# A mixture-of-experts stage: router operands in PSUM, down products 4 chunks behind, chunk 12 partly on VectorE

## The chip, the cores and the metric

One Trainium2 chip, 8 cores. Each pair of cores computes one of four sequences of 256 tokens (width 256); the cores of a pair do the same work up to the last attention stage and then a half of it each. Nothing is exchanged between cores. The metric is the device time in microseconds of the slowest core.

## The reference, cut to what matters

Six stages, each added to x: half of a gated mixture (called moe[0] in the kernel), attention with rotary positions, the mixture again with the same weights (moe[1]), a low-rank expert layer, attention with landmarks, the low-rank layer again. The change touches the two mixture stages and the LayerNorm of the second.

```python
x = x + 0.5 * ffn(layernorm(x)); x = x + attn(layernorm(x)); x = x + 0.5 * ffn(layernorm(x)); ...

def ffn(xt):                      # xt: 256 tokens x 256
    scores = sigmoid(xt @ gate_w.T)                      # 16 experts in 4 groups
    # the 2 groups with the largest maximum stay, the rest is set to 0;
    # of these the 4 best experts; ties go to the lower index
    combine = their scores / sum, 0 elsewhere            # tokens x 16
    h1, h3 = xt @ W1[e].T, xt @ W3[e].T                  # 176 hidden units an expert
    y = sum over e of (silu(h1) * h3 * combine[:, e]) @ W2[e].T
    z = (silu(xt @ Ws1.T) * (xt @ Ws3.T)) @ Ws2.T        # shared expert, 352 units
    return y + z
```

## The kernel before, in words

The hidden units of shared and routed experts are one dimension, cut into CH = 25 chunks of 128; the first SC = 3 hold the shared expert. Every weight and every activation goes into the products as two bf16 parts, high and low, and a product is three: high by high, high by low, low by high.

**Weights** (moe[0] only). SyncE issues x, the identity with small constants, and then the 25 chunks of 128x768 f32 (up, gate and down weights) into a ring of 10 stages. For each chunk ScalarE casts the high part (L1331), GpSimd subtracts the low part in three operations of 128x256 (L1317). Chunk 1 (BY_VECTOR) is split on VectorE instead (`split_high`, `split_low`, L1348 and L1352). The parts stay in SBUF for moe[1]. A stage is free again when its low part is made.

**TensorE** (`moe_tensor`) runs in a written order: LayerNorm transposes, `add_x` (x times 2 into the two banks that gather the result, L489), chunk 0 with the router's logits in its middle (L496), then for each c `up(c)` (12 products, L501) and, from c = LAG on, `down(c - LAG)` (6 products, L536). `up(c)` needs c's two low parts and `h_free` of chunk c - 4, as four PSUM banks hold h1 and h3. At c = COMB_AT = 8 the router's result `comb` is transposed into PSUM (L555). `down(c)` needs `glo(c)`.

**VectorE and ScalarE.** For chunk n ScalarE makes silu(h1) (L453); VectorE `gated(n)`, silu times h3 (L335, L337), which frees the PSUM bank; for routed chunks `combined(n)` multiplies by the transposed router weights (L342); ScalarE `high(n)` casts to bf16 (L462); VectorE `gated_low(n)` subtracts (L349), and that is glo. `gated` and `silu` run AHEAD = 4 chunks ahead of `combined`. LAG is COMB_AT - SC + 1 = 6. ScalarE's casts of weights are placed between: `silu(k)` is followed by the cast of chunk k + 5, and the cast of chunk 4 stands ahead of silu(0).

**The router** (`routing`) is a chain of small VectorE operations over 128x32 numbers, all in SBUF, each waiting for the one before (`link`), with the first `gated` and `gated_low` placed by hand between them. Ties are counted by a running sum in four shifted additions (L408). GpSimd reads SBUF all the while in moe[0]; in moe[1] it has nothing to do.

**LayerNorm** of moe[1]: VectorE takes mean and variance of the attention output in PSUM, GpSimd the power -1/2 (L268), VectorE makes (x - mean) times root (L248), TensorE transposes (L285), ScalarE copies x (L299) and then casts the transposed x to its high part (L444).

Of the kernel before, what the change touches and what calls it, by code (L numbers as in the profile page):

```python
# [21 lines left out]
AX = mybir.AxisListType.X  # L22

NCORES = 8
P = 128
# [48 lines left out]
CF_N = _cols(CF, [("ident", P), ("minus_half", NT), ("half", NT), ("lt4", NGRP * NGRP), ("ones", P), ("lt8", LE * LE), ("not_before", 2 * P),  # L74
# [47 lines left out]
def build(nc, x_in, gate_in, wall_in, wmisc_in, cf_in, cb_in, out):  # L122
    with ExitStack() as ctx:
# [27 lines left out]
        run = slots("run", 3, NT * (8 + E))  # L151
# [56 lines left out]
        ident2_set, ln_var, ln_root, wq_scaled, dve_steps = (sem(n) for n in ("ident2_set", "ln_var", "ln_root", "wq_scaled", "dve_steps"))  # L208
        link = Steps(nc.vector, dve_steps)

        def is_split(eng, c, part=3):

            if c == BY_VECTOR:
                eng.wait_ge(vector_split, 1)
            else:
                eng.wait_ge(w_lo_done, 3 * (c - (c > BY_VECTOR)) + part)
# [6 lines left out]
        ident2 = sb("ident2", P)[:, :]  # L223
        var_eps, rstd, half_root, root_own = (lnt[:, k * NT:(k + 1) * NT] for k in (0, 1, 4, 5))
# [40 lines left out]
        def ln_pool(pool, S, n=NT):  # L265

            pool.wait_ge(ln_var, S.place + 1)
            nc.gpsimd.tensor_tensor(rstd[:, 0:n], var_eps[:, 0:n], c_("minus_half")[:, 0:n], ALU.pow).then_inc(ln_root, 1)  # L268
# [46 lines left out]
        def moe_vector(dve, S, src, ready, order=range(NT), split_high=lambda: None, split_low=lambda: None):  # L315
            ln_vector(dve, S, src, ready, order=order)
            split_high()

            for n, k in enumerate((1, 0)):
# [3 lines left out]
                nc.vector.tensor_copy(tile(xTf, k, SEQ), moe_psT[k][:, 0:SEQ]).then_inc(S["xtf"], 1)  # L323
            for k in range(KT):
# [4 lines left out]
            split_low()  # L329

# [20 lines left out]
            routing(dve, S, gated, gated_low)  # L351
            dve.wait_ge(S["combT"], 1)
            for n in range(SC, CH):
# [3 lines left out]
                if n + AHEAD < CH:  # L357
                    gated(n + AHEAD)
# [8 lines left out]
        def routing(dve, S, gated, gated_low):  # L367
# [5 lines left out]
            col = [rsmall[:, k * NT * E:(k + 1) * NT * E] for k in range(6)]  # L373
            gmax, grank = col[0][:, 0:NT * NGRP], col[0][:, NT * NGRP:2 * NT * NGRP]
            gm3 = gmax.rearrange("p (t g) -> p t g", g=NGRP)
            link(nc.vector.tensor_reduce(gmax, sc4, axis=AX, op=ALU.max))
            shape = [P, NT, NGRP, NGRP]
            other, own = gm3.unsqueeze(2).broadcast_to(shape), gm3.unsqueeze(3).broadcast_to(shape)
            equal_, above_, a = (r[:, 0:NT * NGRP * NGRP].rearrange("p (t e j) -> p t e j", t=NT, j=NGRP) for r in run)
            lower = c_("lt4").rearrange("p (e j) -> p e j", j=NGRP).unsqueeze(1).broadcast_to(shape)  # L380
            link.free(nc.vector.tensor_tensor(above_, other, own, ALU.is_gt))
            link(nc.vector.tensor_tensor(equal_, other, own, ALU.is_equal))
            link(nc.vector.tensor_tensor(a, equal_, lower, ALU.mult))
            link(nc.vector.tensor_tensor(a, a, above_, ALU.add))
            link(nc.vector.tensor_reduce(grank, a, axis=AX, op=ALU.add))
            te = lambda c: c.rearrange("p (t e) -> p t e", e=E)
            masked, above, equal, wts = col[1], col[2], col[3], col[4]
            rank4 = grank.rearrange("p (t g) -> p t g", g=NGRP).unsqueeze(3).broadcast_to([P, NT, NGRP, E // NGRP])
# [3 lines left out]
            top = col[5][:, 0:NT * 8]  # L392
            for t in range(NT):
                link.free(nc.vector.max(top[:, 8 * t:8 * t + 8], masked[:, t * E:(t + 1) * E]))
            link.wait()
            fourth = top.rearrange("p (t k) -> p t k", k=8)[:, :, TOPK - 1:TOPK].broadcast_to([P, NT, E])
            ties = [r.rearrange("p (t e) -> p t e", t=NT) for r in run[0:2]]
            for r in ties:
                link.free(nc.vector.memset(r[:, :, 0:8], 0.0))
            link.free(nc.vector.tensor_tensor(te(above), te(masked), fourth, ALU.is_gt))  # L400
            link.free(nc.vector.tensor_tensor(te(equal), te(masked), fourth, ALU.is_equal))
            link(nc.vector.tensor_tensor(ties[0][:, :, 8:], te(masked), fourth, ALU.is_equal))
            gated_low(0)
            left, wsum = col[0][:, 0:NT], col[0][:, NT:2 * NT]
            link.free(nc.vector.tensor_reduce(left, te(above), axis=AX, op=ALU.add))
            for k in range(4):
                src, dst = ties[k % 2], ties[(k + 1) % 2]
# [1048 lines left out]
```

## Time and profile before

| | |
|---|---|
| median of the runs shown | 206.88 us (206.46 to 225.86) |
| profiled execution | 206.99 us |
| its span, slowest core (core 2) | 205.2 us |
| spans of the eight cores | 203.0 to 205.2 us |
| busy: TensorE, VectorE, ScalarE, GpSimd | 183.0, 140.0, 104.9, 63.6 us |
| first mixture stage, core 2 | 0 to 66.0 us, attention from there to 103.8 |
| second mixture stage, core 2 | up to 158.1 us |

Times of the views are microseconds from the first instruction of the core, durations beside them. What an operation waited for stands in brackets behind it, with the idle time of its engine; the name there is the releaser that came last by the profile, which need not be the one that mattered. Matmuls overlap, so their spacing counts, not their durations. PE is TensorE, PEld its weight load, DVE VectorE, ACT ScalarE, POOL GpSimd, SPq the queue of SyncE.

### The profile page before, as it was taken

What the parts mean: (1) busy time and instruction counts of PE and PEld (TensorE: products, weight loads), DVE (VectorE), ACT (ScalarE), POOL (GpSimd) and SP (SyncE); (2) the same over time, 40 slices, a digit from 0 to 9 for tenths busy, and PEclk for the clock granted to TensorE, in tenths of its full rate; (3) what the DMA queues carried; (4) which work ended last, traced back from release to release, by engine and by line L of the source; (5) the groups of instructions that cost most, each with busy time, mean ns of one, the idle gap of its engine ahead of it and who ended that gap; (6) DMA issues with size and microseconds to landing.
All of it is one profiled execution on the core that took longest, in us unless ns stands there. A gap on an engine that the chain in (4) does not pass through costs nothing.

```text
span 205.2 us, 4247 instructions; the slowest of 8 cores (203.0 to 205.2 us)
## 1 busy us (share of the span) xinstructions
PE 183.0 (89%) x1597; PEld 139.1 (68%) x1597; DVE 140.0 (68%) x382; ACT 104.9 (51%) x245; POOL 63.6 (31%) x95
## 2 busy tenths in 40 slices
PE   7694699999999999897999999999999988898782
PEld 2372588888886354676649898888886646457540
DVE  1678979766768588998256936554658578978652
ACT  2366929776535168998145424233345103659410
POOL 0579999999960105000010000000000104710010
PEclk9999999999999999999699999999999999999998
DMA  5999977699000000000000000000000000000000
GB/s 104 275 290 335 357 238 170 187 280 308 32 0 3 0 0 2 3 0 3 0 0 5 0 3 0 3 0 0 5 0 0 3 0 0 0 0 3 5 0 26
DMA packets 4772, 13.55 MB, mean 66 GB/s; under 512 B 656, under 2 KB 1296, under 8 KB 4624
## 3 DMA queue, kind: packets, MB, share of 16 engines
q1 hardware_dynamic: 4752, 13.28, 21.8%
q8 instruction: 13, 0.21, 0.4%
q14 instruction: 7, 0.06, 0.1%
HBM read 13.14 MB, written 0.13 MB: 65 GB/s over the span
## 4 chain that ended last, share of the span: by engine, by line
PE 60%; DVE 16%; ACT 8%; POOL 5%; DMA 5%; issue 3%; SPq 2%; DVEq 0%; ACTq 0%
PE pp L501 28%; PE pp L536 14%; DMA scratch<-in_wall 5%; POOL w_lo L1317 5%; ACT scratch L700 3%; PE pp L275 2%; ACT scratch L709 2%; DVE scratch L666 2%; PE pp L821 2%; PE pp L952 2%; DVE nmax L660 1%; PE pp L766 1%; DVE stats L234 1%; PE pp L736 1%; DVE xn L250 1%
## 5 line engine op out<-in xcount | busy, mean ns | idle before, releaser
L501 PE MATMUL pp<-xT_hi,w_hi 128*128 128x256 bf16 x200 | 53.9, 273 | 5.2 <-POOL w_lo L1317 5.0
L501 PE MATMUL pp<-xT_hi,w_lo 128*128 128x256 bf16 x200 | 54.0, 273 | 0.3 <-POOL w_lo L1317 0.3
L501 PE MATMUL pp<-xT_lo,w_hi 128*128 128x256 bf16 x200 | 53.5, 272 | 0.0
L1317 POOL TENSOR_TENSOR w_lo<-scratch,w_hi 128x256 bf16<-128x256 f32 x72 | 50.0, 731 | 2.9 <-ACT w_hi L1331 2.8
L268 POOL TENSOR_TENSOR lnt<-lnt,cf 128x2 f32<-128x2 f32 (+1 forms) x6 | 4.1, 690 | 117.9 <-DVE lnt L240 117.9
L453 ACT ACTIVATE silu<-pp 128x256 f32<-128x256 f32 x50 | 18.8, 381 | 35.0 <-PE pp L501 34.9
L337 DVE TENSOR_TENSOR QKT<-silu,pp 128x256 f32<-128x256 f32 x44 | 18.4, 419 | 22.5 <-ACT silu L453 21.9
L536 PE MATMUL pp<-w_hi,ghi 128*128 128x256 bf16 x100 | 27.2, 272 | 0.8 <-DVE glo L349 0.8
L536 PE MATMUL pp<-w_hi,glo 128*128 128x256 bf16 x100 | 27.2, 272 | 0.0
L536 PE MATMUL pp<-w_lo,ghi 128*128 128x256 bf16 x100 | 27.2, 272 | 0.0
L349 DVE TENSOR_TENSOR glo<-g,ghi 128x256 bf16<-128x256 f32 x50 | 26.7, 535 | 0.4
L462 ACT ACTIVATE ghi<-g 128x256 bf16<-128x256 f32 x50 | 20.5, 411 | 10.4 <-DVE g L342 7.0
L501 PEld LDWEIGHTS pp<-xT_hi,w_hi 128*128 128x128 bf16 x200 | 19.3, 98 | 9.6 <-POOL w_lo L1317 6.0
L1331 ACT ACTIVATE w_hi<-scratch 128x768 bf16<-128x768 f32 x24 | 20.0, 836 | 3.4 <-DMA scratch<-in_wall 3.4
L501 PEld LDWEIGHTS pp<-xT_hi,w_lo 128*128 128x128 bf16 x200 | 19.6, 98 | 2.8 <-POOL w_lo L1317 0.5
L501 PEld LDWEIGHTS pp<-xT_lo,w_hi 128*128 128x128 bf16 x200 | 19.6, 99 | 2.2
L342 DVE TENSOR_TENSOR g<-QKT,pp 128x256 f32<-128x256 f32 x44 | 18.2, 415 | 4.0 <-PE pp L555 4.0
L700 ACT ACTIVATE scratch<-pp,nmax 128x256 f32<-128x256 f32 (+1 forms) x48 | 17.6, 493 | 3.0 <-DVE nmax L660 3.0
L275 PE MATMUL pp<-w_hi 128*128 128x512 bf16 x71 | 18.1, 379 | 0.0
L660 DVE TENSOR_REDUCE nmax<-pp 128x4 f32<-128x1024 f32 (+1 forms) x12 | 12.4, 1040 | 2.8 <-PE pp L766 2.6
L779 PE MATMUL pp<-cf,scratch 128*128 128x128 f32 x80 | 12.0, 278 | 1.6 <-DVE scratch L666 1.5
L666 DVE TENSOR_TENSOR scratch<-pp,scratch 128x512 bf16<-128x512 f32 x20 | 13.0, 684 | 0.4 <-ACT scratch L709 0.2
(186 smaller groups left out, 289.3 us busy)
## 6 DMA issues: line engine op xcount, KB each, us to landing
scratch<-in_wall SPq DMA_DIRECT2D x25, 384.0 KB, 6.7
wm<-in_wmisc SPq DMA_DIRECT2D x1, 2312.0 KB, 14.1
cf<-in_const_f SPq DMA_DIRECT2D x1, 353.0 KB, 6.1
x<-in_x SPq DMA_DIRECT2D x2, 128.0 KB, 3.0
cb<-in_const_bf SPq DMA_DIRECT2D x1, 224.0 KB, 6.9
out<-x_own SPq DMA_DIRECT2D x1, 128.0 KB, 1.7
cf<-in_const_f SPq DMA_DIRECT2D x1, 74.0 KB, 3.7
gate<-in_gate SPq DMA_DIRECT2D x1, 16.0 KB, 4.5
```

Of the source, the lines that this page charges most:

```text
L275: nc.tensor.matmul(ps, src[:, 0:P], src[:, P:P + 512], start=True, stop=True)
L337: nc.vector.tensor_tensor(u_s[n % (2 * SLOTS)], silu_s[n % SLOTS], h3(n), ALU.mult).then_inc(S["h_free"], 1)
L342: nc.vector.tensor_tensor(g_s[n % SLOTS], u_s[n % (2 * SLOTS)], psC, ALU.mult).then_inc(S["g"], 1)
L349: nc.vector.tensor_tensor(glo_s[s], g_s[n % SLOTS], ghi_s[s], ALU.subtract).then_inc(S["glo"], 1)
L453: nc.scalar.activation(silu_s[n % SLOTS], h1(n), ACT.Silu).then_inc(S["silu"], 1)
L462: nc.scalar.activation(ghi_s[n % G_SLOTS], g_s[n % SLOTS], ACT.Copy).then_inc(S["ghi"], 1)
L501: return nc.tensor.matmul((h1(c), h3(c))[m], w[:, at], xs[:, k * SEQ:(k + 1) * SEQ], start=first, stop=last, skip_group_check=(c == 0))
L536: mm = nc.tensor.matmul(psY[q], tile(g[s], q, P), w[:, at], start=(S is moe[1] and c == n == 0), stop=(c == CH - 1 and n == 2), skip_group ...
L666: nc.vector.tensor_tensor(PT_lo[m % 4], psPT[m % 3], PT_hi[m % 4], ALU.subtract).then_inc(S["PT_lo"], 1)
L700: e = nc.scalar.activation(Pr[q][:, (2 * a + c) * nk:(2 * a + c + 1) * nk], psS[q][:, a * 512 + c * nk:a * 512 + (c + 1) * nk], ACT.Exp, b ...
L1317: nc.gpsimd.tensor_tensor(w_lo[:, at], tile(w_stage[c % STAGES], m), w_hi[:, at], ALU.subtract).then_inc(w_lo_done, 1)
L1331: nc.scalar.activation(w_hi[:, c * CW:(c + 1) * CW], w_stage[c % STAGES], ACT.Copy).then_inc(w_hi_done, 1)
```

## The change

- The router keeps every second operand or result in PSUM, in free columns of the logits' bank: group maxima, ranks, the fourth best, sums. The group maxima are also made once in SBUF. The running sum of four additions becomes one reduce over an overlapping view. `gated_low(1)` and `gated(4)` move behind `comb`.
- In moe[0], AHEAD is 3 (moe[1]: 4), COMB_AT 6 (8), and down runs 4 chunks behind (6), but the first three downs stand behind up(3), up(4) and up(5).
- VectorE makes the low part of chunk 12 in one operation, between `gated(10)` and `combined(8)`; GpSimd skips it.
- The identity, small constants and the gate's weights are loaded over ScalarE's queue, no longer between SyncE's loads. The powers' exponents are set by GpSimd (`powers`), not loaded.
- In moe[0], `add_x` stands ahead of the transposes, three products of zeros in its old place, and VectorE's cast of chunk 1 behind its two copies.
- In moe[1], LayerNorm only centres; the root comes in through the transposing product, with a diagonal matrix of roots in place of the identity. ScalarE's copies of x go behind the casts.

```diff
-AHEAD = 4
-COMB_AT = 8
-LAG = COMB_AT - SC + 1
+LOW_BY_VECTOR = 12
+WARM_WEIGHTS = 3
+AHEAD = 3, 4
+COMB_AT = 6, 8
+LAG = 4, 6
...
                 for q in range(n):
+                    part = xn[:, q * D + k * P:q * D + (k + 1) * P]
...
-                    tp = nc.tensor.transpose(tile(psT[k], q, P), xn[:, q * D + k * P:q * D + (k + 1) * P], ident)
+                    if S is moe[1]:
+                        pe.wait_ge(S["xn"], NT + q + 1)
+                        tp = nc.tensor.matmul(tile(psT[k], q, P), part, root_diagonal[q], start=True, stop=True,
+                                              skip_group_check=True)
+                    else:
+                        tp = nc.tensor.transpose(tile(psT[k], q, P), part, ident)
...
+            def later_low(c):
+                at = slice(c * CW, (c + 1) * CW)
+                dve.wait_ge(w_hi_done, c)
+                nc.vector.tensor_tensor(w_lo[:, at], w_stage[c % STAGES], w_hi[:, at], ALU.subtract).then_inc(vector_split, 1)
...
-                if n + AHEAD < CH:
-                    gated(n + AHEAD)
+                if n + ahead < CH:
+                    gated(n + ahead)
+                if S is moe[0] and n == LOW_BY_VECTOR - 5:
+                    later_low(LOW_BY_VECTOR)
...
+            gmax_ps, grank_ps, top_ps = (psG[:, 256 + k * 16:256 + k * 16 + n] for k, n in enumerate((NT * NGRP, NT * NGRP, NT * 8)))
+            equal_ps, above_ps, rank_ps, wsum_ps = (psG[:, 320 + k * NT * E:320 + k * NT * E + n]
+                                                    for k, n in enumerate((NT * E, NT * E, NT * E, NT)))
...
-            for k in range(4):
-                src, dst = ties[k % 2], ties[(k + 1) % 2]
-                link(nc.vector.tensor_tensor(dst[:, :, 8:], src[:, :, 8:], src[:, :, 8 - 2 ** k:8 + E - 2 ** k], ALU.add))
-                if k % 2:
-                    gated(1 + k // 2)
+            link.free(nc.vector.tensor_reduce(left, te(above_ps), axis=AX, op=ALU.add))
+            link.free(nc.vector.tensor_reduce(te(rank_ps), ending_here, axis=AX, op=ALU.add))
+            link.wait()
+            gated(1)
...
-            gated_low(1)
-            link(nc.vector.tensor_tensor(wts, wts, above, ALU.add))
-            link(nc.vector.tensor_tensor(wts, wts, score[:, :], ALU.mult))
+            link(nc.vector.tensor_tensor(equal_ps, wts_low, above_ps, ALU.add))
+            link(nc.vector.tensor_tensor(wts, equal_ps, score[:, :], ALU.mult))
+            gated(2)
...
+                if S is moe[0] and SC <= c < 2 * SC:
+                    down(c - SC)
+                if c == COMB_AT[moe.index(S)]:
...
-                if c >= LAG:
-                    down(c - LAG)
-            for c in range(CH - LAG, CH):
+                if c >= lag and not (S is moe[0] and c - lag < SC):
+                    down(c - lag)
+            for c in range(CH - lag, CH):
                 down(c)
...
-            sp.dma_start(cf[:, 0:FIRST], cf_in[:, 0:FIRST]).then_inc(ld_ident, 16)
...
-                if c == 0:
-                    sp.dma_start(gate[:, :], gate_in).then_inc(ld_gate, 16)
...
+                if c == LOW_BY_VECTOR:
+                    continue
...
+            nc.scalar.dma_start(cf[:, 0:FIRST], cf_in[:, 0:FIRST]).then_inc(ld_ident, 16)
+            nc.scalar.dma_start(gate[:, :], gate_in).then_inc(ld_gate, 16)
```

## Rows read from the trace of the kernel before

**Rows 1.** List of cores: span, and mean granted TensorE clock

```profile
core 2: 205.2 us, clock 0.988
...
core 7: 204.6 us, clock 0.998
```

**Rows 2.** Chain of waits, core 2: start us, duration us, what

```profile
17.82 7.96 POOL w_lo L1317 x12
25.79 1.47 PE pp L501 x12
27.26 0.66 PE pp L536 x6
...
59.58 1.32 PE pp L501 x12
```

**Rows 3.** Timeline of TensorE, core 2, at up(5): start, duration, operation, idle before

```profile
20.58 0.27 PE L501 MATMUL pp<-xT_hi,w_hi 128*128 128x256 bf16 x1 [1.90 <-POOL w_lo L1317]
```

**Rows 4.** Timeline of VectorE, core 2, first mixture stage, beside GpSimd

```profile
16.14 0.42 DVE L335 TENSOR_TENSOR g<-silu,pp 128x256 f32<-128x256 f32 x1 [0.39 <-ACT silu L453]
...
20.01 0.42 DVE L335 TENSOR_TENSOR g<-silu,pp 128x256 f32<-128x256 f32 x1
...
21.88 1.23 DVE L413 SCALAR_TENSOR_TENSOR rsmall<-run,rsmall 128x16 f32<-128x16 f32 x2
...
25.23 0.42 DVE L337 TENSOR_TENSOR QKT<-silu,pp 128x256 f32<-128x256 f32 x1
```

**Rows 5.** Timeline of VectorE, core 2, the same steps in the second mixture stage

```profile
111.12 0.42 DVE L335 TENSOR_TENSOR g<-silu,pp 128x256 f32<-128x256 f32 x1 [0.35 <-ACT silu L453]
...
112.64 0.41 DVE L408 TENSOR_TENSOR run<-run 128x32 f32<-128x32 f32 x2
...
114.40 0.38 DVE L413 SCALAR_TENSOR_TENSOR rsmall<-run,rsmall 128x16 f32<-128x16 f32 x2
...
116.70 0.42 DVE L425 TENSOR_TENSOR comb<-rsmall 128x256 f32<-128x256 f32 x1
```

**Rows 6.** Timeline of SyncE's queue, core 2, issues of the first weight chunks

```profile
2.10 0.43 SPq L1299 DMA_DIRECT2D scratch<-in_wall  x1
...
3.04 29.37 SPq L1299 DMA_DIRECT2D scratch<-in_wall  x21
```

**Rows 7.** Timelines of ScalarE and GpSimd, core 2, first mixture stage

```profile
14.92 0.84 ACT L1331 ACTIVATE w_hi<-scratch 128x768 bf16<-128x768 f32 x1 [0.79 <-DMA scratch<-in_wall]
15.67 0.64 ACT L453 ACTIVATE silu<-pp 128x256 f32<-128x256 f32 x2
...
15.84 43.72 POOL L1317 TENSOR_TENSOR w_lo<-scratch,w_hi 128x256 bf16<-128x256 f32 x63 [0.59 <-ACT w_hi L1331]
```

**Rows 8.** Line L349, core 2 (duration ns min/median/max); timeline of the tail behind up(24)

```profile
L349 DVE TENSOR_TENSOR glo<-g,ghi x50: 417/419/947, 17.9 to 156.7; 128x256 bf16<-128x256 f32 x50
...
61.34 0.42 DVE L337 TENSOR_TENSOR QKT<-silu,pp 128x256 f32<-128x256 f32 x1 [0.88 <-ACT silu L453]
...
62.01 0.42 DVE L349 TENSOR_TENSOR glo<-g,ghi 128x256 bf16<-128x256 f32 x1
...
62.57 0.27 PE L536 MATMUL pp<-w_hi,ghi 128*128 128x256 bf16 x1 [0.38 <-DVE glo L349]
```

**Rows 9.** Nearest rows of two new operations: 128x768 subtraction; reduce of 512 elements (chain)

```profile
10.63 0.94 DVE L1352 TENSOR_TENSOR w_lo<-scratch,w_hi 128x768 bf16<-128x768 f32 x1
...
77.55 0.69 DVE nmax L660
```

**Rows 10.** Timelines of VectorE and TensorE, core 2, LayerNorm of the second mixture stage

```profile
105.09 0.99 DVE L248 TENSOR_SCALAR xn<-pp,mv,lnt 128x256 f32<-128x256 f32 x2 [0.84 <-POOL lnt L268]
...
107.11 0.39 PE L501 MATMUL pp<-xT_hi,w_hi 128*128 128x256 bf16 x2 [0.20 <-ACT xT_hi L444]
```

**Rows 11.** Chain of waits, and timeline of ScalarE, of core 7

```profile
26.35 1.47 PE pp L501 x12
...
15.20 0.64 ACT L453 ACTIVATE silu<-pp 128x256 f32<-128x256 f32 x2
```

More of the change, by code:

```diff
@@ L315, in moe_vector @@
         def moe_vector(dve, S, src, ready, order=range(NT), split_high=lambda: None, split_low=lambda: None):
-            ln_vector(dve, S, src, ready, order=order)
-            split_high()
+            ln_vector(dve, S, src, ready, order=order, normalise=S is moe[0])
+            if S is moe[1]:
+                root_ready(dve, S)
+                for q in range(NT):
+                    nc.vector.tensor_scalar(root_diagonal[q], ident, root_of(q), None, ALU.mult).then_inc(S["xn"], 1)
             for n, k in enumerate((1, 0)):
@@ L349, in gated_low @@
                 nc.vector.tensor_tensor(glo_s[s], g_s[n % SLOTS], ghi_s[s], ALU.subtract).then_inc(S["glo"], 1)
-            routing(dve, S, gated, gated_low)
+            ahead = AHEAD[moe.index(S)]
+            routing(dve, S, gated, gated_low, ahead)
             dve.wait_ge(S["combT"], 1)
@@ L365, in moe_vector, with routing @@
                 nc.vector.scalar_tensor_tensor(tile(x, q), psY[q], 0.5, tile(x, q), ALU.mult, ALU.add).then_inc(S["x_new"], 1)
-        def routing(dve, S, gated, gated_low):
+        def routing(dve, S, gated, gated_low, ahead):
             dve.wait_ge(S["score"], 1)
@@ L372, in routing @@
             sc4 = score[:, :].rearrange("p (t g e) -> p t g e", g=NGRP, e=E // NGRP)
[L373 to L376, printed above, removed]
+            te = lambda c: c.rearrange("p (t e) -> p t e", e=E)
+            masked, wts, wts_low = (rsmall[:, k * NT * E:(k + 1) * NT * E] for k in range(3))
@@ L377, in routing @@
+            link(nc.vector.tensor_reduce(gmax_ps, sc4, axis=AX, op=ALU.max))
             shape = [P, NT, NGRP, NGRP]
-            other, own = gm3.unsqueeze(2).broadcast_to(shape), gm3.unsqueeze(3).broadcast_to(shape)
-            equal_, above_, a = (r[:, 0:NT * NGRP * NGRP].rearrange("p (t e j) -> p t e j", t=NT, j=NGRP) for r in run)
+            other = gmax_ps.rearrange("p (t g) -> p t g", g=NGRP).unsqueeze(2).broadcast_to(shape)
+            own = gmax.rearrange("p (t g) -> p t g", g=NGRP).unsqueeze(3).broadcast_to(shape)
@@ L384, in routing @@
[L384 to L388, printed above, removed]
+            link.free(nc.vector.tensor_tensor(equal_, other, own, ALU.is_equal))
+            link(nc.vector.tensor_tensor(before_[:, :, :, 0], other, own, ALU.is_gt))
@@ L425, in routing @@
             nc.vector.tensor_tensor(c4, te(wts).unsqueeze(3).broadcast_to(shape),
-                                    wsum.unsqueeze(2).unsqueeze(3).broadcast_to(shape), ALU.mult).then_inc(S["comb"], 1)
+                                    wsum_ps.unsqueeze(2).unsqueeze(3).broadcast_to(shape), ALU.mult).then_inc(S["comb"], 1)
+            gated_low(1)
+            gated(4)
             gated_low(2)
-            for n in range(5, SC + AHEAD):
+            for n in range(5, SC + ahead):
                 gated(n)
         def moe_scalar(act, S, split):
+            ahead = AHEAD[moe.index(S)]
             nc.scalar.preload_act_table(ACT.Sigmoid)
@@ L436, in moe_scalar @@
                 nc.scalar.activation(ident2, ident, ACT.Copy, scale=2.0).then_inc(ident2_set, 1)
-            else:
-                take_x(act, S, NT, rope, [(tile(x, q), rope_core.psP[q]) for q in range(NT)])
             split(range(0, 1))
@@ L444, in moe_scalar @@
                 nc.scalar.activation(tile(xT_hi, k, SEQ), moe_psT[k][:, 0:SEQ], ACT.Copy).then_inc(S["xhi"], 1)
+            if S is moe[1]:
+                take_x(act, S, NT, rope, [(tile(x, q), rope_core.psP[q]) for q in range(NT)])
             split(range(1, EARLY))
@@ L471, in moe_scalar @@
                 split_for(n)
-            for n in range(SC + 1, SC + AHEAD):
+            for n in range(SC + 1, SC + ahead):
                 silu(n)
@@ L475, in moe_scalar @@
             for n in range(SC, CH):
-                if n + AHEAD < CH:
-                    silu(n + AHEAD)
+                if n + ahead < CH:
+                    silu(n + ahead)
                 high(n)
-                split_for(n + AHEAD - 1)
+                split_for(n + ahead - 1)
         def moe_tensor(pe, S):
-            ln_tensor(pe, S, moe_psT)
+            lag = LAG[moe.index(S)]
             def add_x():
+                for q in range(NT):
+                    pe.wait_ge(ld_x[q], 16)
                 pe.wait_ge(ident2_set, 1)
@@ L489, in add_x @@
                     nc.tensor.matmul(psY[q], ident2, tile(x, q), start=True, stop=False, skip_group_check=True)
+            if S is moe[0]:
+                add_x()
+            ln_tensor(pe, S, moe_psT)
             def logits():
```

71 lines of the change are left out of this document (38 added, 33 removed).

## The prediction

> **What bounds the kernel now.** I read the list of cores first. Core 2 ends last at 205.2 us, core 7 at 204.6 [rows 1]; the profiled execution took 206.99, so 1.8 lie around the span, and the median of the runs shown is 206.88. Core 2's mean clock is 0.988, core 7's 0.998 [rows 1]: 0.01 x 205 = 2.1 us of clock lost more, of which some fell into waits. I take 1.4 of core 2's span for that, as chance, and keep it out of the terms.
>
> Second, the chain of waits. From chunk 7 of the first mixture stage (moe[0]) TensorE runs without a gap: up(7) starts at 25.79, up(24) at 59.58 [rows 2]. Taking off the comb transposes (0.22) and the pipe fill (0.16), a chunk is (33.79 - 0.38) / 17 = 1.965 us: 1.31 for the 12 up products, 0.655 for the 6 of down. Before that TensorE waits much. The chain names GpSimd's w_lo as the reason [rows 2], and so does the wait ahead of up(5) at 20.58 [rows 3]. I don't believe it: GpSimd does 12 subtractions in 7.96 us from 17.82 (chunks 5 to 8, 0.663 each) [rows 2], so the two parts up(7) needs were there by 17.82 + 8 x 0.663 = 23.1. The code also has up(c) wait for h_free of gated(c-4), and VectorE finishes gated(1) and gated(3), started at 20.01 and 25.23, just before up(5) and up(7) start [rows 3, 4]. So the router's chain on VectorE is the bound there. It is slow because its small steps wait for GpSimd: the pair of L413 takes 1.23 us beside GpSimd and 0.38 in the second stage, where GpSimd is idle [rows 4, 5]. From gated(0) to gated(3) is 25.23 - 16.14 = 9.1 us; in the second stage the same piece up to comb's start is 5.6 [rows 4, 5].
>
> **The change, part by part** (on core 2).
>
> *DMA issue.* SyncE issues chunk 0 at 2.10 and chunk 1 at 3.04, 0.47 a slot [rows 6]. With the constants and the gate on ScalarE's queue, chunk 0 is issued 0.47 earlier, all later ones 0.94. silu(0) (15.67) stands behind the cast of chunk 4, which waited for its transfer until 14.92 [rows 7]. The earlier issue is worth between 0 (bandwidth alone sets the landing) and 0.94; I take 0.7, as the transfers are a steady stream that starts earlier. gated(0) then starts at 16.14 - 0.7 = 15.4. The shorter chain ahead of it gives nothing: gated(0) waited for silu(0) anyway [rows 4].
>
> *Router with PSUM operands.* A VectorE operation with one operand in PSUM doesn't wait for GpSimd in this trace: the gated products take 0.42 at every place [rows 4, 5, 8]. So the new chain is the second stage's, edited: from gated(0) at 111.12 to comb's end at 116.70 + 0.34 is 5.92 [rows 5]. Off: four scan steps (two pairs of 0.41, with gaps 0.89), the second equality (0.1), gated_low(1) and gated(4), moved behind comb (0.34 each). On: one reduce over 32 x 16 = 512 elements; the nearest row is the 512-element reduce of 0.69 [rows 9], I take 0.65. That gives 4.9; gated_low(1) behind it 0.42. Both gated_low's have two operands in SBUF; L349 takes 0.42 to 0.95 over the run [rows 8]: +0.2 each, 0 to 0.53. Sum 5.8, between 5.3 and 6.4 with the reduce. glo(1) is ready at 15.4 + 5.8 = 21.2.
>
> *down(0) to down(2) right behind up(3) to up(5).* down(1) now waits for glo(1), and everything behind it in TensorE's order too. From the end of an L349 to the product is 0.14 (62.01 + 0.42 to 62.57) [rows 8], so down(1) starts at 21.35. down(0), which waits for glo(0) near 17.2, and up(4) are done by 19.3, inside this wait. Then down(1), up(5), down(2), up(6) and the comb transposes: 2 x 0.655 + 2 x 1.31 + 0.22 = 4.15, and up(7) starts at 25.5 instead of 25.79, with two downs and the transposes (1.53) done that before came later. **Gain 1.8** (0.9 to 2.6).
>
> *What 4 behind costs.* Let E be the end of up(c). In the tail E is 59.58 + 1.31 = 60.89 [rows 2]; gated starts at 61.34 (E + 0.45), the combined product a third later (E + 0.79), gated_low at 62.01 (E + 1.12) [rows 8]. With the distance of 6 this glo is needed one whole chunk later; with 4 behind and 3 ahead it is glo(c-3), needed by down(c-3) at E + 1.965. It is ready at E + 1.12 + (0.42 to 0.95) + 0.14 = E + 1.68 to 2.21. Uncontended it holds; contended it is up to 0.25 late. GpSimd's operations come every 43.72 / 63 = 0.694, three in 2.08 [rows 7], so against a chunk of 1.965 the wait for the running one grows by 0.115 a chunk and then falls back. Now a late glo delays TensorE, and the pair settles where each chunk lasts 2.08: TensorE locks to GpSimd, **0.115 a chunk**. From about chunk 9 to GpSimd's end near TensorE's chunk 21, 9 to 13 chunks: **1.0 lost**, 0 to 1.5. The first one, down(3) behind the comb transposes: combined(3) at +0.42, gated, combined(4), glo(3) at +1.42 to 2.0, +0.14, against a need at +0.22 + 1.31: **0.5 lost**, 0.1 to 0.7.
>
> *Chunk 12 on VectorE.* A 128x768 subtraction took 0.94 [rows 9]; it stands between gated(10) and combined(8), ahead of gated_low(7). glo(7) is ready at E + 0.79 + 0.86 (to the next start) + 0.33 + (0.42 to 0.95) + 0.14 = E + 2.54 to 3.07, with the wait for GpSimd 0.53 more, against E + 1.965: **1.0 lost once**, 0.5 to 1.6. GpSimd ends 2.08 earlier, which buys nothing: TensorE never waited for it past 23.1.
>
> *Tail.* Behind up(24) five downs instead of seven; the work is only moved, and counted in the 1.8. Waiting: down(21) needs glo(21) at E + 1.68, and TensorE is there at E + 0.66: 1.02, against 0.38 before [rows 8]. **0.65 lost.**
>
> *add_x ahead of the transposes, three warming products, VectorE's cast behind the copies.* They lie in a stretch where TensorE waits for x, w_lo(0) and chunk 3; nothing of it reaches gated(0). 0; if up(0) were the bound, 0.3 gain.
>
> *LayerNorm of the second stage.* The centred x now doesn't wait for GpSimd's power: the two operations of 0.99 start a microsecond before 105.09 [rows 10], and behind the power only two scalings of half their width stand, about 0.5 (estimated from the 0.99). ScalarE's two copies of x go behind xT_hi. up(0) started at 107.11 [rows 10]: **gain 0.5**, 0 to 0.9. The rest of the second stage has no wait of TensorE on the router; 0.
>
> Sum on core 2: -1.8 + 1.0 + 0.5 + 1.0 + 0.65 - 0.5 = +0.85. Core 7 starts up(7) at 26.35, with silu(0) at 15.20 [rows 11]. By the same steps its new up(7) is 15.67 - 15.20 = 0.47 earlier than core 2's, at 25.05, so it gains 1.3 + 1.53 = 2.8 where core 2 gains 1.8: 204.6 + 0.85 - 1.0 = 204.45. Core 2 without its 1.4 is 203.8 + 0.85 = 204.65. Before, the slowest without that chance was core 7's 204.6. The slowest core stays where it was: 0.05 on 206.99 or on the median of 206.88, between which I take **206.9**.
>
> **The rivals.**
> (a) *The waits of the short distance hide in each other*: no lock, chunk 12 in a lull (0.5), the first wait 0.1, issue worth 0.94. Then 1.8 + 0.24 - 0.5 - 0.1 - 0.65 + 0.5 = 1.3 gained on core 2 where the forecast loses 0.85: 206.9 - 2.15 = 204.8. For it: VectorE still idles in each chunk, 0.88 ahead of gated(24) [rows 8]. Against: that idling lies ahead of gated, not behind it.
> (b) *The early issue starts everything sooner*: silu(0) comes 2.9 us earlier, 2.2 more than I take, on top of (a): 204.8 - 2.2 = 202.6. Against: the casts follow the transfers [rows 7].
> (c) *The lock at a higher price*: GpSimd loses each glo's 0.34 in full while TensorE is locked to it, so that three of its operations last 3 x 0.663 + 0.34 = 2.33 and each chunk costs 2.33 - 1.965 = 0.365. Its place is down(c-3) behind up(c+1), it decides wherever a glo is ready later than E + 1.965, and over 11 chunks it is 4.0 instead of 1.0: 206.9 + 3.0 = 209.9. Against it: GpSimd's 0.694 an operation over 63, glo's among them [rows 7]. With my price and the upper ends (1.5, 0.7, 1.6) the time is 206.9 + 0.5 + 0.2 + 0.6 = 208.2. The Trainium skill ("SBUF — State Buffer", Who interferes with whom) states the rule behind the high price: of a GpSimd operation and a VectorE operation with two SBUF inputs, the one that comes second blocks for the whole instruction of the other. By that rule the time would be the 209.9; 0.694 speaks against it.
> (d) *The PSUM operands don't keep VectorE clear of GpSimd*: the chain stays at 9 us, down(1) starts 3.5 later: 210.5, and above 211 with (c). Against: the 0.42 rows.
>
> **How the numbers follow.** Forecast 206.9: 0.56, own range 205.9 to 208.3. (a) 0.25, (b) 0.06, (c) 0.08, (d) 0.05. The range for 8 in 10 leaves out (b), half of (c) and (d): 204.2 to 209.2. Two per cent, 4.1 us, is about what a measurement of this kernel can tell from no change: faster only with (b) and little of (a), 0.07; slower with (d) together with (c), 0.05; 0.88 between.
>
> **What would show it.** Right: the router's two-operand steps near 0.2 beside GpSimd; TensorE waiting some 2 us for glo(1) ahead of down(1); the pitch of chunks 9 to 21 near 2.08; one gap near 1 us ahead of down(7); first stage's end within 1 us of before. Wrong: a pitch of 1.965 throughout, a later or earlier gated(0) by over 1 us, or GpSimd slowed by the chunk-12 subtraction so that up(24) waits for w_lo.

## The result and the profile after

The changed kernel takes 209.66 us (median of 4 runs, 209.31 to 209.97), 1.0129 times the kernel before (95% interval 1.0098 to 1.016): 2.8 us slower, clear of no change though less than 2%, and above my range of 204.2 to 209.2. The profiled execution took 209.74. Ratios are formed from the fast executions alone, as the cores of a die are now and then some per cent slower whatever the kernel (the 225.86 among the runs before).

List of cores of the changed kernel, as in [rows 1]:

```profile
core 2: 207.9 us, clock 0.978
...
core 6: 207.6 us, clock 0.992
```

For comparing kernels I use means over the eight cores of the profiled execution, because the landing of the weights differs from core to core; each is of one execution. "Stage" is the time from the start of silu(0) to the first LayerNorm statistics of the attention stage, "LN" from the last statistics to up(1) in the second mixture stage, "to end" from those statistics to the end of the span (it holds LN).

| us, mean of 8 cores | first cast | silu(0) | stage | attention | LN | to end | span |
|---|---|---|---|---|---|---|---|
| before | 6.90 | 14.80 | 50.77 | 36.29 | 6.04 | 101.90 | 203.76 |
| after | 7.56 | 15.16 | 52.51 | 36.52 | 6.40 | 102.65 | 206.84 |

Of the 3.08 us more in the mean span, 1.74 lie in the stage, 0.75 behind the last statistics (0.36 of them in LN), 0.36 ahead of silu(0) and 0.23 in attention.

The chain of waits of the changed kernel, core 2, answers to [rows 2] (start, duration, what):

```profile
16.05 0.42 DVE g L356
...
18.85 0.39 DVE rsmall L438 x2
...
20.49 0.42 DVE QKT L358
...
21.24 0.34 DVE glo L370
21.72 0.81 PE pp L568 x6
...
27.15 0.46 DVE glo L370
27.75 0.81 PE pp L568 x6
...
34.83 0.98 DVE w_lo L350
36.14 0.49 DVE glo L370
36.77 0.82 PE pp L568 x6
37.58 1.31 PE pp L533 x12
...
41.73 1.31 PE pp L533 x12
43.04 0.76 PE pp L568 x6
43.80 1.31 PE pp L533 x12
...
58.31 1.31 PE pp L533 x12
...
62.24 1.32 PE pp L533 x12
```

Three things are to be seen. First, the router works as intended: from gated(0) at 16.05 to gated(3) at 20.49 are 4.4 us, where they were 9.1 [rows 4]; the pair of L438 takes 0.39 where that of L413 took 1.23 [rows 4]. Some of that is work taken out of the chain; in the second stage, where GpSimd is idle, the same piece is 4.49 before (from 111.12 [rows 5]) and 4.30 after. So on core 2 the old chain lost 4.6 us beside GpSimd, and the new one loses 0.1. The ends of these pieces in VectorE's timelines, core 2, the kernel before and then the changed one:

```profile
115.61 0.42 DVE L337 TENSOR_TENSOR QKT<-silu,pp 128x256 f32<-128x256 f32 x1
```

```profile
113.57 0.42 DVE L356 TENSOR_TENSOR g<-silu,pp 128x256 f32<-128x256 f32 x1 [0.44 <-ACT silu L480]
...
117.87 0.42 DVE L358 TENSOR_TENSOR QKT<-silu,pp 128x256 f32<-128x256 f32 x1
```

Second, TensorE now waits by name for glo (L370) at down(1), down(3) and down(7). Third, from 41.73 to 58.31 lie eight chunks of 2.07 us instead of 1.965, and nothing in the chain names a reason: each step there is TensorE on TensorE, the down group a little longer (0.76 for 0.66).

VectorE's timeline of the same stretch points to the reason. The changed kernel, core 2:

```profile
46.23 0.76 DVE L370 TENSOR_TENSOR glo<-g,ghi 128x256 bf16<-128x256 f32 x1
47.64 0.42 DVE L358 TENSOR_TENSOR QKT<-silu,pp 128x256 f32<-128x256 f32 x1 [0.65 <-ACT silu L480]
...
48.31 0.76 DVE L370 TENSOR_TENSOR glo<-g,ghi 128x256 bf16<-128x256 f32 x1
```

and the kernel before, core 2:

```profile
46.29 0.86 DVE L349 TENSOR_TENSOR glo<-g,ghi 128x256 bf16<-128x256 f32 x1
...
48.25 0.42 DVE L349 TENSOR_TENSOR glo<-g,ghi 128x256 bf16<-128x256 f32 x1
```

Before, glo took 0.86 in one chunk and 0.42 in the next: it met GpSimd's operations at a drifting phase, and nobody waited for it. Afterwards it takes 0.75 or 0.76 in every chunk from 44 to 57 us. The three engines have locked to one period, 2.07 us, the time of GpSimd's three subtractions. GpSimd's own operations in this stretch (duration ns min/median/max), changed kernel, core 2:

```profile
L1352 POOL TENSOR_TENSOR w_lo<-scratch,w_hi x12: 666/669/851, 44.0 to 51.6; 128x256 bf16<-128x256 f32 x12
```

From start to start two of three take 0.63 and the third, on which the glo falls, 0.81. So GpSimd alone would need 1.89 us a chunk, less than TensorE's 1.965; it is the glo itself, at 0.18, that makes its period longer than TensorE's. The mean of 0.694 [rows 7] hides this. On all eight cores the pitch of these chunks is 2.07 on the mean.

LayerNorm of the second mixture stage, changed kernel, core 2, VectorE and then TensorE (answers to [rows 10]):

```profile
106.17 0.48 DVE L256 TENSOR_SCALAR xn<-pp,mv 128x256 f32<-128x256 f32 x1
106.57 0.16 DVE L246 TENSOR_SCALAR lnt<-mv 128x2 f32<-128x2 f32 x1
...
107.56 0.48 DVE L332 TENSOR_SCALAR root_diagonal<-cf,lnt 128x128 f32<-128x128 f32 x2 [0.46 <-POOL lnt L274]
```

```profile
108.00 1.13 PE L294 MATMUL pp<-root_diagonal,xn 128*128 128x128 f32 x8 [0.24 <-DVE root_diagonal L332]
```

In the kernel before the same place of TensorE's timeline was:

```profile
105.68 1.00 PE L285 MATMUL pp<-cf,xn 128*128 128x128 f32 x4
```

The f32 product with root_diagonal is eight instructions for the transposes' four, and the variance (L246) now stands behind the first centring (L256), so that GpSimd's power starts later. From the last statistics it starts after 1.39 us instead of 1.00; the products start 0.47 behind its end instead of 0.63; up(1) starts 3.82 behind the first of them instead of 3.69. That is the 0.36, and it is the same on all eight cores.

### The profile page after: what moved, and what is told of

The parts are those of the page before. It is cut to its first block, busy times and chain, and to the rows that moved or that the text cites. A ratio compares the mean times of both kernels' runs of the same rounds, so it can differ in the third digit from the quotient of the medians.

```text
span 207.9 us, 4252 instructions; the slowest of 8 cores (205.8 to 207.9 us)
## 1 busy us (share of the span) xinstructions
PE 186.1 (89%) x1604; PEld 140.1 (67%) x1604; DVE 135.1 (65%) x375; ACT 104.9 (50%) x245; POOL 62.2 (30%) x94
## 4 chain that ended last, share of the span: by engine, by line
PE 60%; DVE 20%; ACT 9%; DMA 5%; issue 4%; SPq 1%; POOL 0%; DVEq 0%; ACTq 0%
PE pp L533 27%; PE pp L568 15%; DMA scratch<-in_wall 5%; ACT scratch L734 2%; PE pp L281 2%; ACT scratch L743 2%; DVE scratch L700 2%; PE pp L855 2%; PE pp L986 2%; DVE nmax L694 1%; DVE xn L256 1%; PE pp L800 1%; DVE stats L240 1%; PE pp L770 1%; DVE glo L370 1%
## 5 line engine op out<-in xcount | busy, mean ns | idle before, releaser
L533 PE MATMUL pp<-xT_lo,w_hi 128*128 128x256 bf16 x200 | 54.3, 277 | 0.0
L1352 POOL TENSOR_TENSOR w_lo<-scratch,w_hi 128x256 bf16<-128x256 f32 x69 | 48.4, 739 | 3.4 <-ACT w_hi L1366 3.4
L274 POOL TENSOR_TENSOR lnt<-lnt 128x2 f32<-128x2 f32 (+1 forms) x6 | 4.1, 691 | 121.0 <-DVE lnt L246 121.0
L370 DVE TENSOR_TENSOR glo<-g,ghi 128x256 bf16<-128x256 f32 x50 | 25.7, 513 | 0.4
L568 PEld LDWEIGHTS pp<-w_hi,ghi 128*128 128x128 bf16 x100 | 9.7, 97 | 9.9 <-issue 6.4
```

Of the source, the lines that this page charges most:

```text
L370: nc.vector.tensor_tensor(glo_s[s], g_s[n % SLOTS], ghi_s[s], ALU.subtract).then_inc(S["glo"], 1)
L533: return nc.tensor.matmul((h1(c), h3(c))[m], w[:, at], xs[:, k * SEQ:(k + 1) * SEQ], start=first, stop=last, skip_group_check=(c == 0))
L568: mm = nc.tensor.matmul(psY[q], tile(g[s], q, P), w[:, at], start=(S is moe[1] and c == n == 0), stop=(c == CH - 1 and n == 2), skip_group ...
L1352: nc.gpsimd.tensor_tensor(w_lo[:, at], tile(w_stage[c % STAGES], m), w_hi[:, at], ALU.subtract).then_inc(w_lo_done, 1)
```

## The experiments

The theory after this reading is called A where a text doesn't define it otherwise: the distance of 4 with its three early downs makes TensorE wait for glo in three places, and this outweighs what the router gains. Its rivals were the other parts: the loads, LayerNorm, the chunk-12 subtraction. All kernels are edits of the changed one, except the one called router only.

**The distance back to 6** (AHEAD 4, COMB_AT 8, LAG 6, no early downs, the chunk-12 subtraction one turn earlier; the rest stays; of the edit the three constants are shown).

```
-AHEAD = 3, 4
-COMB_AT = 6, 8
-LAG = 4, 6
+AHEAD = 4, 4
+COMB_AT = 8, 8
+LAG = 6, 6
...
```

> The changed kernel with the old distances in the first mixture stage: AHEAD 4, COMB_AT 8, LAG 6, no early downs (the chunk-12 subtraction moved one turn earlier, behind gated(10) as before); all else of the change stays. Theory A (the short distance eats what the router gains): the wait ahead of down(1), the one behind the comb transposes (0.6), the lock to GpSimd (1.2), the chunk-12 wait (1.1) and the longer tail wait (0.65) go; the stage becomes bound by GpSimd's w_lo early and runs at 1.965 a chunk late; its end comes 3 to 4.5 us earlier than in the changed kernel, time 205.5 to 206.5. Theory B (the loss is the later landing of the weights and the second LayerNorm, the distance is neutral): within 0.5 of the changed kernel, 209.2 to 210.

Measured 206.17 us, ratio to before 0.9946 (0.9917 to 0.9975); stage 48.50. The short distance, with the early downs and the smaller AHEAD and COMB_AT that belong to it, costs 4.0 of stage time, and without it the change is a small gain, clear of no change but less than 2%. It is the main cause of the slower stage.

**GpSimd makes chunk 12 again.** `LOW_BY_VECTOR = 99`.

> The changed kernel with chunk 12 wholly on GpSimd again. Theory A: the wait ahead of down(7) falls from about 0.7 to at most 0.2, but the pitch of 2.07 a chunk stays, and lasts one chunk longer since GpSimd ends 2.08 later: 0.5 to 0.9 less, 208.8 to 209.2. Theory B: no difference, 209.7. Rival C (GpSimd was the bound and the relief was needed): up(24) waits for w_lo, 210.5 to 211.5.

Measured 209.39, ratio 1.0099 (1.0064 to 1.0134), which the time alone doesn't tell from the changed kernel; stage 51.77, 0.74 less. The wait ahead of down(7) is gone and the 2.07 pitch runs from 32.24 to 59.14 (core 3): 13 chunks locked.

**LayerNorm as before** (transposes, roots on VectorE, ScalarE's copies first).

> The changed kernel with the old LayerNorm of the second mixture stage (root in the centring, transposes with the identity, x copied first). The prediction's step said the new one gains 0.5: then 210.2. The trace after shows eight transposing products in 1.13 us where four took their time before, and up(1) 6.39 behind the second statistics instead of 6.04: then 0.35 less, 209.3.

Measured 209.74, ratio 1.0121 (1.0064 to 1.0177): by time, nothing; the four times lie between 208.58 and 210.74, too far apart to show 0.7. By cores, LN is 6.04 or 6.05 on all eight and "to end" 101.96: 0.7 won back. The mean span of that execution is 206.07, 0.77 less, though silu(0) came 0.33 later, at 15.49.

**The loads back on SyncE's queue** (constants, gate).

> The changed kernel with the identity, constants and gate loaded on SyncE's queue in the old places. The prediction's step (earlier issue worth 0.7): silu(0) 0.7 later on the mean of the cores, 210.3. Rival (a second queue interleaves and delays the weights, as the trace after suggests with ScalarE's first cast later on five of eight cores): mean silu(0) from 15.2 back to 14.8, 209.3. If it is only chance of the landing: 209.7 and a mean within 0.2.

Measured 209.74, ratio 1.0116 (1.0074 to 1.0159); silu(0) 15.02, first cast 7.33, stage 52.40. Undoing the early issue cost nothing, so it had won nothing. By itself this run doesn't tell a loss from chance (0.14 in silu(0)).

**Router only**: the kernel before with nothing but the new `routing`.

> The kernel before with the new router alone (PSUM operands, one windowed reduce), nothing else of the change. Theory A: up(7) no longer waits for gated(3) and starts with its w_lo near 23, some 2.5 us earlier; but GpSimd, which then makes the low part of all 24 chunks at 2.08 each, becomes the bound at the end: up(24) starts when its w_lo is there, only 0.3 to 0.7 earlier than before. First stage's end minus silu(0) 50.1 to 50.5 (before 50.8 on the mean of the cores), time 0.3 to 0.7 below before. Theory B (the router's chain was the only bound): the whole 2.3 us of the run with distance 6 are won here too, ratio 0.988.

Measured 206.76, ratio 0.9977 (0.9953 to 1.0002); stage 50.21. Chain of waits, core 2:

```profile
11.28 11.96 POOL w_lo L1319 x17
23.28 1.48 PE pp L503 x12
...
46.22 1.44 PE pp L503 x12
...
48.31 1.48 PE pp L503 x12
...
50.45 1.45 PE pp L503 x12
```

The time isn't told from that of the kernel before. up(7) starts at 23.28 instead of 25.79, as the faster chain promises. But 2.5 us won there give 0.56 in the stage: now TensorE has caught up with GpSimd, every up from 33.50 on waits for its low part (1.44 to 1.48 for 1.31), and the chunk takes 2.10 to 2.14. The bound moved from the router to GpSimd. That makes the relief of GpSimd by chunk 12 worth something: with both (distance 6 above) the stage is 48.50. How much of the 1.7 between them is chunk 12's is not shown, as no kernel takes it alone.

**Distance 4, early downs put back in line** (down(0) to down(2) behind up(4) to up(6)).

```
-                if S is moe[0] and SC <= c < 2 * SC:
-                    down(c - SC)
...
-                if c >= lag and not (S is moe[0] and c - lag < SC):
+                if c >= lag:
```

> The changed kernel, still 4 behind, but down(0) to down(2) in turn behind up(4) to up(6) instead of up(3) to up(5). Theory A (TensorE idles ahead of down(1) for glo(1)): up(5) now fits into that wait, 1.3 us less, the rest as in the changed kernel: first stage's end minus silu(0) 51.2, time 208.3. Rival: another wait takes its place, 209.5.

Measured 208.31, ratio 1.0069 (1.0046 to 1.0093); stage 50.73, 1.78 less than the changed kernel. The early downs put up(5), which could have run, behind the wait for glo(1): 1.31. And with down(2) in line behind the comb transposes, up(7) and down(3) stand 0.66 later, so that glo(3) is there in time: on no core does TensorE wait over 0.3 ahead of down(3), where it waited 0.4 to 0.5 on all eight. The lock and the wait of chunk 12 stay. Chain of waits, core 2:

```profile
22.15 0.82 PE pp L568 x6
...
26.46 0.65 PE pp L568 x6
```

**GpSimd writes zeros instead of subtracting** (the low parts of the weights of all chunks but 1 and 12 are left out of the result).

```
-                    nc.gpsimd.tensor_tensor(w_lo[:, at], tile(w_stage[c % STAGES], m), w_hi[:, at],
-                                            ALU.subtract).then_inc(w_lo_done, 1)
+                    nc.gpsimd.memset(w_lo[:, at], 0.0).then_inc(w_lo_done, 1)
```

> The changed kernel with GpSimd writing zeros into w_lo instead of subtracting (the low parts of the weights of all chunks but 1 and 12 are left out of the result): GpSimd reads nothing, its 69 operations and their order stay. Theory A (the glo subtractions wait for GpSimd's running operation and TensorE locks to its period): every L370 takes 0.42, the pitch of chunks 14 to 21 falls from 2.07 to 1.965, down(7) still waits for the chunk-12 subtraction by 0.5 or so; 1.0 to 1.6 less over the stage, 208.2. Rival D (the 2.07 comes from TensorE, ScalarE or the distance itself): the pitch stays 2.07.

Measured 208.41, ratio 1.0078 (1.0049 to 1.0108); stage 50.84, 1.67 less. Line L370 of its core 1 (ns min/median/max), and its chain of waits:

```profile
L370 DVE TENSOR_TENSOR glo<-g,ghi x50: 417/419/426, 16.3 to 156.9; 128x256 bf16<-128x256 f32 x50
```

```profile
35.41 0.95 DVE w_lo L350
...
37.18 0.81 PE pp L568 x6
...
41.92 1.31 PE pp L533 x12
...
43.89 1.31 PE pp L533 x12
```

In the changed kernel the same line reads:

```profile
L370 DVE TENSOR_TENSOR glo<-g,ghi x50: 416/419/874, 17.0 to 159.1; 128x256 bf16<-128x256 f32 x50
```

With GpSimd reading nothing no glo takes over 426 ns, and the pitch is 1.965 again although the distance is still 4. The wait of chunk 12 stays: it is VectorE's own time. So the lock is contention between glo and GpSimd's subtractions, shown. GpSimd's operations are also shorter here (0.31 us), but that is not what frees glo: of the 200 glo's of the stage on the eight cores 111 ran beside one of them, and none of these took over 0.421. The Trainium skill ("SBUF — State Buffer", Who interferes with whom) says that a VectorE instruction with two SBUF inputs contends with a GpSimd instruction that reads SBUF, not with one that only writes it; 426 against 874 ns agrees.

The three parts about add up: 1.78 (early downs), 0.74 (chunk 12) and 1.67 (contention with GpSimd, the lock most of it) are 4.2, against 4.0 for the distance as a whole.

**Distance 5** (AHEAD 3, COMB_AT 7, LAG 5, no early downs).

> The changed kernel with 5 behind (COMB_AT 7, LAG 5, down(0) behind up(5)), AHEAD 3, chunk 12 as in the change. Theory A (4 is just past the threshold, 5 has a whole chunk of 1.965 of slack): no lock, no wait ahead of down(7), pitch 1.965 from up(8) on until w_lo is the bound; first stage's end minus silu(0) 48.5 to 49.3, time 206.0 to 206.8. Rival E (every chunk of distance taken off costs alike): half way between 206.2 and 209.7, 207.9.

Measured 205.88, ratio 0.9939 (0.9913 to 0.9965); stage 48.00. Chain of waits, core 4:

```profile
16.22 1.94 POOL w_lo L1350 x3
...
19.73 1.47 PE pp L533 x12
...
46.05 1.31 PE pp L533 x12
...
48.02 1.31 PE pp L533 x12
...
53.91 1.41 PE pp L533 x12
...
55.98 1.41 PE pp L533 x12
```

The pitch is 1.97, with no wait for a glo; behind the start only the last three chunks wait noticeably for GpSimd's w_lo. Against 4 without early downs (50.73) the stage is 2.7 shorter: one chunk more of slack removes the lock and the chunk-12 wait at once. And 5 is no worse than 6 (48.50). Time and stage came out a little below what theory A gave.

**Distance 5 with the old LayerNorm.**

> Distance 5 and, in the second mixture stage, the old LayerNorm; the rest as in the change. The parts add up if they are independent: distance 5 measured 0.9939 of before, the LayerNorm is 0.36 on each core plus some 0.3 in the last microseconds: 205.2 against 207.1, ratio 0.991. If the LayerNorm's part was chance: 0.994.

Measured 205.64, ratio 0.9903 (0.9868 to 0.9938); stage 48.27, LN 6.04, "to end" 101.98, which is 0.63 less than with the new LayerNorm at distance 5. The ratio fits the sum of the parts, 0.991, though its interval overlaps that of distance 5 alone.

**The same with loads and add_x as before.**

> As the run beside it, and with the identity and the gate back on SyncE's queue and add_x back behind the transposes (the start of the kernel before). If the new start costs what the mean first cast says (7.5 against 6.9 to 7.0 on the mean of the cores), silu(0) comes 0.2 to 0.3 earlier: 205.0, ratio 0.990. If the start is neutral: the same as the run beside it. The prediction's step (early issue worth 0.7): 205.9.

Measured 204.66, ratio 0.9869 (0.9832 to 0.9906); silu(0) 15.16, first cast 7.40 (15.47 and 7.92 in the one above). The two were timed together: 0.98 less.

**ScalarE's copies of x first again**, on the changed kernel.

```
+            else:
+                take_x(act, S, NT, rope, [(tile(x, q), rope_core.psP[q]) for q in range(NT)])
             split(range(0, 1))
```

> The changed kernel, with ScalarE's two copies of x in the second mixture stage back ahead of its xT_hi copies, as before; the matmuls with root_diagonal stay. In the changed kernel the stretch from the last LayerNorm statistics to up(1) of the second stage is 6.40 on the mean of the cores (6.04 before), and from those statistics to the end 102.65 (101.90 before). Theory A (the eight instructions of the f32 matmul and the later power cost the 0.36): the copies lie in the wait for TensorE's products, so the stretch stays at 6.3 to 6.5. Rival B (moving the copies is what costs: they now delay nothing ahead but something behind): it returns to about 6.05. For the 0.3 that come in the last microseconds: if the moved copies cause them the rest returns to 102.3, if not it stays at 102.65. The time by A: 209.4 to 209.8; by B 209.0 to 209.4.

Measured 209.45, ratio 1.0134 (1.0057 to 1.0211); LN 6.40, "to end" 102.60. The copies are not the cause of either; what is left for the 0.36 is the later power and the products with root_diagonal, which no run takes apart.

**Distance 5, old LayerNorm, loads as before, add_x first.**

> Down products 5 behind, LayerNorm of before, and the constants and the gate back on SyncE's queue; add_x stays ahead of the transposes. It splits what the kernel with both the loads and add_x put back won (204.66, against 205.64 with neither; mean start of silu(0) 15.16 against 15.47, first weight cast 7.40 against 7.92). If the loads' queue is what costs: silu(0) near 15.15, time 204.5 to 204.9. If add_x ahead of the transposes costs: silu(0) near 15.5, time 205.4 to 205.8. Both ranges are near what a run of this kernel tells apart; 0.3 in silu(0) may also be the spread of the transfers.

Measured 204.59, ratio 0.9894 (0.9818 to 0.997); silu(0) 14.82, first cast 7.12, stage 47.91, mean span 201.29. add_x ahead of the transposes costs nothing that can be seen, and silu(0), 0.65 earlier than in the first kernel with distance 5 and the old LayerNorm, points to the loads. By ratio it isn't shown: 0.9894 and 0.9903 are the same within their intervals, and 0.3 in silu(0) can be chance. This kernel and the one with add_x put back too are equally fast (204.59 and 204.66, about 1.1 to 1.3% under before) and beat both kernels of the case.

## Why the prediction missed

**What held.** The mechanisms in the first mixture stage, and most of their sizes, on core 2:

| term, us | predicted | measured |
|---|---|---|
| gated(0) to the end of glo(1) | 5.8 | 5.53 |
| locked pitch | 2.08 | 2.07 |
| up(7) behind silu(0), with two downs and the transposes more done | -1.1 | -1.36 |
| lock, sum | 1.0 | 1.43 |
| chunk 12 ahead of down(7) | 1.0 | 0.81 |
| first wait (down(3)) | 0.5 | 0.55 |
| tail, up(24) to the statistics | -0.66 | -0.66 (5.51 after, 6.17 before) |
| silu(0) to the end of the stage | +2.05 | +2.09 (52.17 after, 50.08 before) |

The tail's -0.66 is two downs fewer (-1.31) and 0.65 of waiting. The chunk-12 term is 37.58 - 34.80 = 2.78 less 1.965. The first wait is up(7) to up(8), 28.56 - 26.04, less 1.965. The lock is 0.107 on each of the eight chunks from 41.73 (0.86 in all) and 0.57 in the chunks from 28.56 to 41.73, chunk 12's wait left out. That the whole stage comes within 0.04 is partly luck: the lock cost 0.4 more than its term, and the faster router and chunk 12 made up for it. The lock's mechanism was right, its price of 0.115 a chunk near the 0.107; but GpSimd's three operations are 0.63, 0.63 and 0.81, not three of 0.694. The router's parts add up to 5.7 in the prediction, where it writes 5.8.

**What failed.** Four steps, on one sum: predicted 206.9, measured 209.74 in the profiled execution.

1. *The early DMA issue, gain 0.7.* It won 0.1 on core 2 (silu(0) at 15.58, [rows 7] has 15.67) and on the mean of the cores it won nothing. Timeline of ScalarE, core 2, casts of chunk 3 and the table load behind it, the kernel before and then the changed one:

```profile
11.90 0.84 ACT L1331 ACTIVATE w_hi<-scratch 128x768 bf16<-128x768 f32 x1 [0.80 <-DMA scratch<-in_wall]
```

```profile
12.59 0.84 ACT L1366 ACTIVATE w_hi<-scratch 128x768 bf16<-128x768 f32 x1 [0.97 <-DMA scratch<-in_wall]
...
13.54 1.28 ACT L475 ACT_TABLE_LOAD   x1
...
15.58 0.64 ACT L480 ACTIVATE silu<-pp 128x256 f32<-128x256 f32 x2
```

   The term was read from the wrong transfer. From the start of the cast of chunk 3 ScalarE has 2.99 us of work of its own up to silu(0): that cast, the scores, a table load of 1.28, the cast of chunk 4. On six of eight cores before and on all eight after silu(0) stands 2.99 behind that start (3.00 at most), and chunk 4 is there in time; its wait of 0.79 [rows 7] was the exception of core 2. There the change took away 0.78 ahead of the cast of chunk 4, but chunk 3, issued 0.96 earlier, was cast 0.69 later. The gate's weights, which used to land behind chunk 0 (7.11 and 6.88 on the mean of the cores), now land ahead of it (4.30 and 7.54).

   Over the nine kernels with the loads on ScalarE's queue silu(0) is 15.19 in the mean and the first cast 7.56; over the five with SyncE's alone 14.95 and 7.16. The first casts of the kernels overlap little (7.25 to 7.92 against 6.90 to 7.40), the silu(0) more (14.98 to 15.49 against 14.80 to 15.16), so a loss of 0.2 there is likely and not shown. I had 0 (bandwidth alone sets the landing) to 0.94 as ends, excluded a loss without a reason, and took the upper half: "the transfers are a steady stream that starts earlier" was an assumption. The small loads now run beside the first chunk instead of in turn with it, which fits its later landing; no run moves one of them alone. The Trainium skill ("DMA: Bandwidth & Descriptors", Issuing engines are not separate DMA queues) says that issuing from several engines saves only sequencer time and that all run on the same 16 DMA engines; the first cast, 0.40 later with the issue 0.47 earlier, agrees. Worth 0.6 on core 2.

2. *LayerNorm, gain 0.5.* It lost 0.36 on every core (6.04 to 6.40). I priced the transposes with root_diagonal as the old ones (they are eight instructions, 1.13 for 1.00) and left out that the variance waits behind the first centring (0.39 later to GpSimd's power). Worth 0.86.

3. *"The rest of the second stage has no wait of TensorE on the router; 0."* True for the router, but behind LN the changed kernel takes another 0.4 to its end on the mean of the cores and 0.3 on core 2 (101.90 - 6.04 = 95.86 before, 102.65 - 6.40 = 96.25 after; 95.91 with the old LayerNorm). It lies in the very last transfer, the write of the result, from its issue to its landing; before and after, core 2 (KB, median us):

```profile
out<-x_own SPq DMA_DIRECT2D x1, 128.0 KB, 1.7
```

```profile
out<-x_own SPq DMA_DIRECT2D x1, 128.0 KB, 2.0
```

   It goes with the new LayerNorm; copying x earlier didn't remove it. The records of the DMA engines show what differs: in the kernels with the new LayerNorm a load of instructions of 8 KB starts within 1.5 us behind the issue of that write, on all 64 cores of the eight profiled executions, and the write takes 1.86 to 2.32 us; in the six kernels with the old one there is none behind it on any of the 48 cores, and it takes 1.72 to 1.98, mean 1.76. That the load delays the write is read from their meeting; no run moves it by itself, and why the load falls there is open. Worth 0.3.

4. *The slowest core.* I took 1.4 us of clock off core 2 as chance, found core 7 gaining 1.0 more, and so let +0.85 on core 2 come out as 0 on the slowest. The extra gain is there: the stage of core 7 grew by 0.79, that of core 2 by 2.09. But the chance came again, on core 2 and on core 7 too. The end of the attention stage of the changed kernel, core 2 and at the same place core 3 (busy times of PE, PEld, DVE, ACT and POOL, then granted clock):

```profile
99.80:103.20 3.40, 3.40 (x21) 2.61 (x19) 0.00 (x0) 0.11 (x1) 0.00 (x0) 0.50 0.00 0
```

```profile
99.20:102.60 3.40, 2.97 (x24) 2.17 (x22) 0.94 (x4) 0.58 (x3) 0.00 (x0) 1.00 0.00 0
```

   Core 2 is granted half the clock there (1.2 GHz for 2.4), and full clock in the 4.8 us before, of which TensorE was busy for 3.8, and again behind it; before the change it had the same from 97.9 to 101.4. The stage takes 36.1 on most cores and 37.5 to 37.8 on one to four of the eight in every profiled execution; it did on core 2 before and does on cores 2 and 7 after. And without any dip core 6 ends at 207.6, as its silu(0) came at 16.30. The slowest of eight usually has one or the other, before and after, so the median holds it on both sides and core 2's own sum should have stood: 207.8. Worth 0.8 to 0.9.

With these, 206.9 + 0.6 + 0.86 + 0.3 + 0.85 = 209.5, against 209.7. Each was small, all four went the same way, and my range had taken in hardly more than the errors of the waits.

**The rivals.** (c) named 209.9 and came close by luck: its price of 0.365 a chunk isn't there (0.107 measured). GpSimd loses 0.18 to a glo and not its 0.34, and starts from 0.63 an operation and not 0.663, so three last 2.07 and not 2.33. Of the rule of the Trainium skill that the prediction names with (c) ("SBUF — State Buffer", Who interferes with whom) the trace bears out that either engine delays the other; a loss of the whole 0.34 on GpSimd's side it doesn't show. (a) is wrong, the lock and the chunk-12 wait are both in the trace. (b) is wrong, silu(0) came 0.1 earlier on core 2 and 0.36 later on the mean of the cores. (d) is wrong, the PSUM operands keep the router clear of GpSimd (4.4 us beside it, 4.3 in the second stage). One side remark also fell: that GpSimd's relief "buys nothing" holds only while the distance of 4 is the bound; in the runs with 5 or 6 only the last three chunks wait for it, where the router alone had every chunk from 33.50 on wait.

## What to carry to other kernels

A shorter distance between producer and consumer saved nothing here while the pipe was full; count the consumer's slack at the worst phase of every engine that delays the producer, and keep one step more: here 4 chunks cost 4 us against 6, and 5 cost nothing. When a bound is removed, look at once at the next one (GpSimd's pace was then 2.10 to 2.14 a chunk, TensorE's 1.965) and change both together. Read a term from several cores: the one wait that priced the early issue was there on one core of eight. Don't book a gain for an earlier DMA issue or for an edit that adds work to another engine unless a row shows it, and don't take chance off one side of a maximum over cores.

## What the runs showed of the hardware that I had not expected

- Engines that delay each other can lock: with glo just late, glo takes 0.75 to 0.76 us in every chunk and TensorE, VectorE and GpSimd run at 2.07 instead of 1.965; with a GpSimd that only writes, at 1.965.
- The price on GpSimd's side: a 128x256 subtraction takes 0.63 us from start to start, and 0.81 when one glo falls on it.
- An f32 128x128 product in place of a transpose is two instructions (x8 for x4), 1.13 us for 1.00.
- With small loads moved to a second issuing engine the first weight chunk was cast 0.40 later (7.56 against 7.16, means of nine and five profiled executions), though issued 0.47 earlier.
- A write of 128 KB at the end took 1.73 us from issue to landing on the mean of the cores before, and 2.07 after, with a load of instructions beside it.
- The attention stage takes 1.4 to 1.7 us more on one to four of the eight cores; on core 2 of the changed kernel the granted clock was 0.50 from 99.8 to 103.2 us and 1.00 around it, while core 3, at the same place with the same instructions, kept 1.00. Which cores changes from one execution to the next. Between 10 and 15 us core 2 of the changed kernel had 0.66 on the mean, but TensorE waited for glo(1) behind it, and nothing came of it.
